# New places for the steps of a hand-ordered two-layer kernel, with fewer filler products

## The chip, the cores and the metric

One core of a Trainium2 chip. TensorE (PE, with PEld for its weight loads), VectorE (DVE), ScalarE (ACT), GpSimd (POOL) and the DMA queue of SyncE (SP) run side by side, each through its own list of instructions, and wait for each other on semaphores. The metric is the device time of one run in microseconds (us), median of several runs.

## The reference

Sixteen sequences of 256 tokens with 128 channels go through two layers, all in float32; cut to what matters:

```python
xn = layernorm(x)                                  # per token
q, k, v = xn @ Wq, xn @ Wk, xn @ Wv                # 16 query heads, 4 key/value heads, 64 wide
q, k = rope(q), rope(k)                            # pairs of even and odd columns turned
probs = softmax(where(causal, q @ k.T / 8, -1e30))
att = (probs @ v) @ Wo
y = square(relu(xn @ W_fc.T)) @ W_proj.T
for _ in range(5):                                 # spiking neuron, the same y five times
    reset = mem - 1 > 0
    mem = 0.9 * mem + y - reset
    spikes += mem - 1 > 0
x = x + att + spikes / 5

xn = layernorm(x)
h = layernorm(xn) * ln1_w + ln1_b
k, v, r = (mix(h, shift(h)) @ W.T for W in (Wk, Wv, Wr))     # shift: the token before
rwkv = sigmoid(r) * wkv(k, v)                      # a scan over the 256 tokens
x2 = xn @ short_W.T + rwkv @ att_Wo.T
g = layernorm(x2) * ln2_w + ln2_b
kv = square(relu(mix(g, shift(g)) @ ffn_Wk.T)) @ ffn_Wv.T
rwkv_block = x2 + sigmoid(mix(g, shift(g)) @ ffn_Wr.T) * kv
fourier = real(ifft(fft(xn) @ w_freq)) + bias      # one 128 x 128 matrix, built once
x = x + rwkv_block + fourier
```

## The kernel before

The 4096 tokens are worked through in eight chunks of 512 columns, two sequences each. Each engine walks a list of named steps; a step is the part of one piece of work that this engine does (`x2` on PE is two products, `x2` on ScalarE the copy of their result). A table gives each step a *place* on each engine's list, a number counted in score units: a chunk's attention is cut into 24 units of 512 columns of scores, in pairs (an even and an odd unit are the two halves of the 128 rows). `LAGS` gives the places of the steps of a unit relative to it, `EACH_SEQUENCE` and `EACH_CHUNK` those of the rest; a place above 24 puts the step into the next chunk's turn, so one turn of the loop works on three chunks at once (x2 and what follows it belong to two chunks back). `HEAD` and `TAIL` place the first and last chunk's steps apart; in the tail the last chunk is taken in halves (`@0`, `@1`). Sorting by place is all that sets the order:

```python
found.append((place - turn * NU, -turn, name))
return [(chunk, name) for place, chunk, name in sorted(found, key=lambda x: x[0])]
```

The turns are: start and first (the head and chunk 0), second, five turns of a hardware loop, last, and tail.

The steps that matter here, with their lines:

- `score` (L612, L617): a burst of products of rotated queries and keys and of the causal mask, for two units into the two s_banks. It waits until the exponentials of the pair before have been read out of them. The queries and keys are turned by the `rope0` to `rope4` steps (products L572 to L574, VectorE and GpSimd behind them, then DMAs of SP that place them).
- `top` (VectorE, L953) takes the row maxima, `exps` (ScalarE, L793) the exponentials and their sums, `rden` and `norm` (VectorE, GpSimd L1171) divide.
- `turn` (PE, L629) transposes the probabilities, `copy` (ScalarE, L809) brings them to SBUF, `weigh` (PE, L647) is the product with v, `leave` (ScalarE, L818) copies its result out.
- `V`, `fc0`, `fc1` (L572 to L574), `att` and `y` (L594) belong to the first layer; `k`, `v`, `r`, `my` (L568) to the second's time mix; `kk0` to `kk3`, `gr` (L568) and `kv0`, `kv1` (L594) to its channel mix. ScalarE's part of `kk` is the relu (L898), POOL's the square.
- `x2` is a product with short_W (L729) and one of rwkv with att_Wo (L731). The second waits for `rwkv`, which VectorE finishes at L1109 (`wkv7`). ScalarE copies the result to x_sb (L886), and `x2t` transposes it (L557).
- All these products but score, turn and weigh write into three w_banks in rotation; opening one waits for the reader of its use three back.
- `warm0` to `warm7` are fillers: `WARM[name]` products of the identity with itself into a bank that nobody reads (L564). Before, their numbers are 24, 2, 13, 15, 2, 1, 11 and 15; warm6 and warm7 stand in the head, the others in the tail.

## Time and profile before

| | |
|---|---|
| median of 3 runs | 731.57 us (730.88 to 732.97) |
| the profiled execution's own time | 733.5 us |
| its span in the trace | 731.7 us |
| mean granted clock of PE | 0.981 |
| PE busy | 677.4 us (93%) |
| VectorE, ScalarE, GpSimd busy | 497.3, 504.9, 484.6 us |

The profiled execution lies 1.93 us above the median. In a timeline a row is start, duration, engine and line, the operation with the tile it writes and those it reads, its shape, how many records stand in the row (`x8`), and in brackets the idle time ahead of it and what ended it. A float32 product leaves two records in the trace, a transposition one. The ends of products are modelled, so what a product takes from PE is read from its start to the next start. The table by stretch gives the stretch, its length, the busy time and instruction count of PE, PEld, DVE, ACT and POOL in this order, the granted clock of PE, the DMA share and GB/s.

### The profile page before, as it was taken

The numbers are of one execution on the slowest core, as the hardware profiler recorded it, in microseconds if no ns is written. First come the engines' busy times: TensorE is split into PE (matmuls) and PEld (weight loads), VectorE is DVE, ScalarE is ACT, GpSimd is POOL, SyncE is SP. The second block draws the span as 40 slices with busy tenths as digits, with TensorE's granted clock in tenths as the row PEclk, the third lists the DMA queues.
The fourth block names the chain that finished last, engine by engine and source line by source line (L and its number), as shares of the span: only waits on it lengthen the run. The fifth ranks groups of instructions, "written<-read, shape, count | busy, mean of one in ns | idle before, by whom it ended". The sixth has DMA issues, their size and how long they took to land. (4 is left out here: it accounts for less than half of the span.)

```text
span 731.7 us, 15238 instructions
## 1 busy us (share of the span) xinstructions
PE 677.4 (93%) x4416; PEld 472.1 (65%) x4416; DVE 497.3 (68%) x1211; ACT 504.9 (69%) x1619; POOL 484.6 (66%) x476
## 2 busy tenths in 40 slices
...
DMA packets 35464, 31.51 MB, mean 43 GB/s; under 512 B 6112, under 2 KB 32480, under 8 KB 35424
## 3 DMA queue, kind: packets, MB, share of 16 engines
...
## 5 line engine op out<-in xcount | busy, mean ns | idle before, releaser
L1171 POOL TENSOR_TENSOR probs<-probs,rden 128x512 f32<-128x512 f32 x192 | 205.6, 1080 | 110.0 <-DVE rden L1010 109.6
L793 ACT ACTIVATE probs<-s_bank,negmax 128x256 f32<-128x256 f32 (+1 forms) x512 | 207.7, 426 | 49.6 <-DVE negmax L953 49.6
L953 DVE TENSOR_REDUCE negmax<-s_bank 128x2 f32<-128x512 f32 (+1 forms) x192 | 123.4, 684 | 110.5 <-PE s_bank L617 110.5
L809 ACT ACTIVATE probsT<-t_bank 128x512 f32<-128x512 f32 x192 | 113.5, 617 | 40.1 <-PE t_bank L629 40.1
L612 PE MATMUL s_bank<-k_rot,q_rot 64*128 64x256 f32 (+1 forms) x1024 | 112.3, 350 | 10.2 <-ACT probs L793 6.3
L629 PE MATMUL t_bank<-ident,probs 128*128 128x128 f32 x768 | 114.4, 276 | 4.9 <-POOL probs L1171 4.8
L612 PEld LDWEIGHTS s_bank<-k_rot,q_rot 64*128 64x128 f32 x1024 | 77.6, 192 | 62.4 <-issue 44.1
L1178 POOL TENSOR_TENSOR direct<-direct,crossed 128x512 f32<-128x512 f32 x80 | 101.9, 1283 | 21.0 <-DVE crossed L1028 20.7
L629 PEld LDWEIGHTS t_bank<-ident,probs 128*128 128x128 f32 x768 | 90.4, 141 | 34.9 <-issue 16.7
L793 ACT ACTIVATION_READ_ACCUMULATOR probs<-s_bank,negmax 128x1 f32 x512 | 108.6, 212 | 0.0
L647 PE MATMUL o_bank<-probsT,v_sb 128*64 128x256 f32 (+1 forms) x640 | 104.6, 440 | 0.0
L1027 DVE TENSOR_TENSOR direct<-w_bank,rot 128x512 f32<-128x512 f32 x80 | 54.2, 678 | 22.8 <-PE w_bank L574 21.9
L1156 POOL TENSOR_TENSOR small<-small,m_half 128x2 f32<-128x2 f32 (+2 forms) x34 | 39.9, 1173 | 43.8 <-DVE small L940 43.1
L594 PE MATMUL w_bank<-o_T,wo 128*128 128x256 f32 x256 | 59.1, 380 | 0.1
L647 PEld LDWEIGHTS o_bank<-probsT,v_sb 128*64 128x64 f32 x640 | 37.7, 137 | 29.7 <-issue 14.7
L818 ACT ACTIVATE o_T<-o_bank 128x512 f32<-128x512 f32 x64 | 39.0, 610 | 22.9 <-PE o_bank L647 22.8
L1028 DVE TENSOR_TENSOR crossed<-w_bank,rot 128x512 f32<-128x512 f32 x80 | 54.3, 679 | 0.0
L594 PEld LDWEIGHTS w_bank<-o_T,wo 128*128 128x128 f32 x256 | 47.5, 190 | 6.7 <-issue 0.3
L1218 POOL TENSOR_TENSOR hid<-hid 128x512 f32<-128x512 f32 (+1 forms) x36 | 36.6, 1021 | 16.9 <-ACT hid L898 16.9
L617 PE MATMUL s_bank<-maskb,identb 128*128 128x256 bf16 (+1 forms) x192 | 45.4, 318 | 0.0
L572 PE MATMUL w_bank<-xnT,wq_upper 128*128 128x256 f32 x128 | 42.6, 333 | 0.0
L1010 DVE RECIPROCAL rden<-den 128x2 f32<-128x2 f32 (+1 forms) x192 | 28.1, 159 | 20.5 <-ACT probs L793 19.2
...
## 6 DMA issues: line engine op xcount, KB each, us to landing
q_rot<-direct SPq DMA_DIRECT2D x256, 64.0 KB, 2.0
...
```

What stands on the lines that cost most here:

```text
L594: ins = mm(w[:, cols], lhsT[:, f, :], rhs[:, f, cols], start=(f == 0), stop=(f == n - 1))
L612: mm(s_bank[(u + lane) % S_BUFS][:, i * nk:(i + 1) * nk], q, k_rot[rows, G, b * S:b * S + nk], start=(i == 0), stop=False, skip_group_chec ...
L617: mm(diag, identb[:], maskb[:].unsqueeze(1).broadcast_to([P, n, P]), start=False, stop=True, skip_group_check=True).then_inc(s_done, 1)
L629: ins = tr(t_bank[u % T_BUFS][:, dst * P:(dst + 1) * P], probs[:, u % P_BUFS, src * P:(src + 1) * P], W["ident"][:])
L647: ins = mm(o_bank[lane * D:lane * D + D, at * P:at * P + n], v_sb[:, b * 2 + kt, head:head + D], probsT[:, (u - 1 + lane) % PT_BUFS, kt * ...
L793: ins = act_fn(p[:, i, :], s[:, i, :], ACT.Exp, bias=negmax[:, u % S_BUFS, i:i + 1], accum_out=den[:, u % P_BUFS, i:i + 1])
L809: act_fn(probsT[:, u % PT_BUFS, :], t_bank[u % T_BUFS][:], ACT.Copy).then_inc(pt_done, 1)
L953: nc.vector.tensor_reduce(negmax[:, u % S_BUFS, 0:n], heads(s_bank[u % S_BUFS], n), AX_X, ALU.max, negate=True).then_inc(negmax_done, 1)
L1027: tt(direct[i % NR][:], w, W["rot"][:, 0, :].unsqueeze(1).broadcast_to([P, 2, S]), ALU.mult).then_inc(rope_prod, 1)
L1028: tt(crossed[i % 2][:, ::-1, :], w, W["rot"][:, 1:3, :], ALU.mult).then_inc(rope_prod, 1)
L1171: tt(p, p, rden[:, u % P_BUFS, 0:n].unsqueeze(2).broadcast_to([P, n, 512 // n]), ALU.mult).then_inc(normed_p, 1)
L1178: tt(direct[i % NR][:], direct[i % NR][:], crossed[i % 2][:], ALU.add).then_inc(rope_done, 2)
```

## The change

Every number in the five tables is set anew, and with them the order of the steps on all engines; and WARM's. No step is added or left out. One line of each kind:

```diff
-    PE: {"weigh": (-2.92, 5.005, 4.93, 3.51), "score": (0.01, 0.01, 0.01, 0.01), "turn": (3.08, 2.33, 2.99, 2.91)},
+    PE: {"weigh": (-3.31, 5.005, 5.005, 3.37), "score": (0.01, 0.01, 0.01, 0.01), "turn": (3.29, 2.54, 2.99, 2.72)},
...
-WARM = {"warm0": 24, "warm1": 2, "warm2": 13, "warm3": 15, "warm4": 2, "warm5": 1, "warm6": 11, "warm7": 15}
+WARM = {"warm0": 10, "warm1": 1, "warm2": 8, "warm3": 7, "warm4": 8, "warm5": 1, "warm6": 3, "warm7": 1}
```

PE's list in a loop turn, around the third burst (score4, the 128x256 row), before. The ISA and REGISTER_ALU rows only count; in this list a product is one row entry, not two records:

```order
L629 MATMUL t_bank<-ident,probs 128x128 x4
L313 REGISTER_ALU
L612 MATMUL s_bank<-k_rot,q_rot 128x256 x4
L617 MATMUL s_bank<-maskb,identb 128x2x128 x2
L729 MATMUL w_bank<-xn1T,short 128x512
L731 MATMUL w_bank<-rwkv,a_wo 128x512
L623 REGISTER_ALU
L629 MATMUL t_bank<-ident,probs 128x128 x4
L313 ISA
L557 MATMUL w_bank<-ident,x_sb 128x128 x4
```

and after:

```order
L629 MATMUL t_bank<-ident,probs 128x128 x8
L729 MATMUL w_bank<-xn1T,short 128x512
L731 MATMUL w_bank<-rwkv,a_wo 128x512
L313 REGISTER_ALU
L612 MATMUL s_bank<-k_rot,q_rot 128x256 x4
L617 MATMUL s_bank<-maskb,identb 128x2x128 x2
L313 ISA
L557 MATMUL w_bank<-ident,x_sb 128x128 x4
```

The burst has moved behind x2, and what stands between x2 and x2t is the burst instead of turn2, which now comes later; turn0 and turn1 (x8) stand together.

PE's list of a loop turn from score12 (the first 128x128 row) to score14, before:

```order
L612 MATMUL s_bank<-k_rot,q_rot 128x128 x8
L617 MATMUL s_bank<-maskb,identb 128x512 x2
L568 MATMUL w_bank<-gmixed,f_wk 128x512
L623 REGISTER_ALU
L629 MATMUL t_bank<-ident,probs 128x128 x8
L557 MATMUL w_bank<-ident,zh_tok 128x128 x4
...
L647 MATMUL o_bank<-probsT,v_sb 64x256 x4
...
L568 MATMUL w_bank<-gmixed,f_wk 128x512
...
L568 MATMUL w_bank<-gmixed,f_wr 128x512
...
L612 MATMUL s_bank<-k_rot,q_rot 128x128 x8
```

and after:

```order
L612 MATMUL s_bank<-k_rot,q_rot 128x128 x8
L617 MATMUL s_bank<-maskb,identb 128x512 x2
L568 MATMUL w_bank<-gmixed,f_wk 128x512
L557 MATMUL w_bank<-ident,zh_tok 128x128 x4
...
L629 MATMUL t_bank<-ident,probs 128x128 x4
...
L568 MATMUL w_bank<-gmixed,f_wk 128x512
L629 MATMUL t_bank<-ident,probs 128x128 x4
...
L568 MATMUL w_bank<-gmixed,f_wr 128x512
...
L647 MATMUL o_bank<-probsT,v_sb 64x256 x4
...
L612 MATMUL s_bank<-k_rot,q_rot 128x128 x8
```

The product with v (L647) now stands directly ahead of score14, and kk2 between turn10 and turn11. Shortly before this stretch, turn8 has changed places with `y`, so that y follows it; the same kind of move puts weigh17 ahead of score22.

ScalarE's list around exps14 and exps15 (the two 128x128 x4 rows), before; the two 128x512 L898 rows are the relus of kk2 and kk3:

```order
L898 ACTIVATE hid<-w_bank 128x512
L774 REGISTER_ALU
L903 ACTIVATE gate<-w_bank 128x512
L788 REGISTER_ALU
L793 ACTIVATE probs,den<-s_bank,negmax 128x128 x4
L774 REGISTER_ALU
L898 ACTIVATE hid<-w_bank 128x512
L788 REGISTER_ALU
L793 ACTIVATE probs,den<-s_bank,negmax 128x128 x4
L818 ACTIVATE o_T<-o_bank 128x4x128
```

and after:

```order
L898 ACTIVATE hid<-w_bank 128x512
L774 REGISTER_ALU
L903 ACTIVATE gate<-w_bank 128x512
L830 ACTIVATE xnT<-w_bank 128x256
L788 REGISTER_ALU
L793 ACTIVATE probs,den<-s_bank,negmax 128x128 x4
L788 REGISTER_ALU
L793 ACTIVATE probs,den<-s_bank,negmax 128x128 x4
L774 REGISTER_ALU
L898 ACTIVATE hid<-w_bank 128x512
L818 ACTIVATE o_T<-o_bank 128x4x128
```

kk3's relu has moved from between the two to behind both.

PE's list in the tail, from x2 of the last chunk's second half, before:

```order
L729 MATMUL w_bank<-xn1T,short 128x256
L731 MATMUL w_bank<-rwkv,a_wo 128x256
L564 MATMUL s_bank<-ident 128x128 x15
L557 MATMUL w_bank<-ident,x_sb 128x128 x2
L557 MATMUL w_bank<-ident,g_tok 128x128 x2
L564 MATMUL s_bank<-ident 128x128 x2
L568 MATMUL w_bank<-gmixed,f_wk 128x256
```

and after, from the fillers ahead of it:

```order
L564 MATMUL s_bank<-ident 128x128 x7
L729 MATMUL w_bank<-xn1T,short 128x256
L731 MATMUL w_bank<-rwkv,a_wo 128x256
L557 MATMUL w_bank<-ident,x_sb 128x128 x2
L557 MATMUL w_bank<-ident,g_tok 128x128 x2
L564 MATMUL s_bank<-ident 128x128 x8
L568 MATMUL w_bank<-gmixed,f_wk 128x256 x2
```

warm3 (L564, 15 and now 7 products) has moved from behind x2@1 to ahead of it, and warm4, behind gT@0, has grown from 2 products to 8.

In the head, warm6 and warm7 together fall from 26 products to 4, VectorE casts the weights of `fc` behind the first two maxima instead of ahead of them, and rope and load steps change places on all engines.

## Rows read from the trace of the kernel before

**Rows 1.** The table by stretch of the span; each clock is the mean granted in the stretch.
```profile
343.48:425.36 81.88, 80.20 (x527) 54.65 (x527) 60.53 (x147) 62.47 (x202) 60.25 (x58) 1.00 0.16 42
707.00:710.40 3.40, 3.09 (x12) 2.91 (x13) 0.25 (x1) 1.15 (x3) 0.73 (x1) 0.50 0.00 0
712.65:731.70 19.05, 11.68 (x50) 8.68 (x48) 5.41 (x17) 5.89 (x15) 7.41 (x12) 0.89 0.04 14
```

**Rows 2.** TensorE's timeline, from 345.97 to 351.55: start, duration, instruction.
```profile
345.97 1.14 PE L612 MATMUL s_bank<-k_rot,q_rot 64*128 64x256 f32 x8
...
347.27 1.02 PE L729 MATMUL w_bank<-xn1T,short 128*128 128x512 f32 x2
348.13 1.02 PE L731 MATMUL w_bank<-rwkv,a_wo 128*128 128x512 f32 x2
348.99 0.60 PE L629 MATMUL t_bank<-ident,probs 128*128 128x128 f32 x4
349.99 0.65 PE L557 MATMUL w_bank<-ident,x_sb 128*128 128x128 f32 x4 [0.40 <-ACT x_sb L886]
...
351.19 0.60 PE L629 MATMUL t_bank<-ident,probs 128*128 128x128 f32 x4
351.55 0.36 PE L572 MATMUL w_bank<-wv_upper,xnT 128*128 128x256 f32 x1
```

**Rows 3.** ScalarE's timeline at the same time.
```profile
349.27 0.60 ACT L886 ACTIVATE x_sb<-w_bank 128x512 f32<-128x512 f32 x1 [2.37 <-PE w_bank L731]
```

**Rows 4.** VectorE's timeline at the same time.
```profile
343.43 1.72 DVE L1101 RECIPROCAL quot<-quot 128x256 f32<-128x256 f32 x1
...
345.73 0.69 DVE L1109 SCALAR_TENSOR_TENSOR rwkv<-num,quot 128x512 f32<-128x512 f32 x1
```

**Rows 5.** TensorE's timeline, from 366 to 389.
```profile
366.14 1.08 PE L647 MATMUL o_bank<-probsT,v_sb 128*64 128x256 f32 x8
367.16 1.14 PE L612 MATMUL s_bank<-k_rot,q_rot 64*128 64x256 f32 x8
...
375.77 0.66 PE L629 MATMUL t_bank<-ident,probs 128*128 128x128 f32 x4
376.77 0.66 PE L629 MATMUL t_bank<-ident,probs 128*128 128x128 f32 x4 [0.34 <-POOL probs L1171]
...
379.77 1.02 PE L568 MATMUL w_bank<-gmixed,f_wr 128*128 128x512 f32 x2
380.87 1.16 PE L612 MATMUL s_bank<-k_rot,q_rot 64*128 64x128 f32 x16
...
388.20 1.13 PE L612 MATMUL s_bank<-k_rot,q_rot 64*128 64x256 f32 x8 [0.26 <-ACT probs L793]
```

**Rows 6.** ScalarE's timeline, from 372 to 387.
```profile
372.03 0.60 ACT L809 ACTIVATE probsT<-t_bank 128x512 f32<-128x512 f32 x1 [0.83 <-PE t_bank L629]
...
380.68 0.62 ACT L809 ACTIVATE probsT<-t_bank 128x512 f32<-128x512 f32 x1
...
386.16 0.60 ACT L898 ACTIVATE hid<-w_bank 128x512 f32<-128x512 f32 x1
```

**Rows 7.** TensorE's timeline in the tail, from 707 to 716.
```profile
707.31 1.22 PE L731 MATMUL w_bank<-rwkv,a_wo 128*128 128x256 f32 x2 [4.22 <-DVE rwkv L1109]
708.32 4.49 PE L564 MATMUL s_bank<-ident 128*128 128x128 f32 x30
712.65 0.38 PE L557 MATMUL w_bank<-ident,x_sb 128*128 128x128 f32 x2
...
715.68 0.70 PE L568 MATMUL w_bank<-gmixed,f_wk 128*128 128x256 f32 x2 [1.99 <-DVE gmixed L1117]
```

**Rows 8.** ScalarE's timeline in the tail.
```profile
708.56 0.38 ACT L886 ACTIVATE x_sb<-w_bank 128x256 f32<-128x256 f32 x1 [5.49 <-PE w_bank L731]
```

**Rows 9.** TensorE's timeline in the head, from 22 to 29.
```profile
22.66 1.16 PE L612 MATMUL s_bank<-k_rot,q_rot 64*128 64x128 f32 x16 [1.05 <-DMA q_rot<-direct]
...
28.25 2.08 PE L612 MATMUL s_bank<-k_rot,q_rot 64*128 64x128 f32 x16 [2.47 <-DMA q_rot<-direct]
```

More of the change, by code:

```diff
@@ L84 @@
+    SP: {"ln": 0.07, "rope0": 1.77, "rope1": 4.54, "rope2": 5.33, "rope3": 7.71, "rope4": 8.26},
 }
 EACH_CHUNK = {
-    PE: {"att0/0": 24.32, "att1/0": 24.91, "att0/1": 30.07, "att1/1": 30.28, "x1t": 32.57, "zhT": 37.92,
-          "zT": 40.16, "k": 42.2, "v": 45.31, "r": 45.93, "my": 46.26, "x2": 52.15, "x2t": 53.26, "gT": 57.78,
-          "kk0": 59.82, "kk1": 60.37, "kk2": 61.93, "gr": 61.99, "kk3": 63.07, "kv0": 64.37, "kv1": 64.85},
-    ACTS: {"x1t": 31.99, "x1n": 35.59, "zhT": 37.5, "zT": 39.96, "v": 44.97, "wkv2": 45.97, "r": 47.27,
-          "x2": 51.35, "x2t": 51.59, "x2n": 54.26, "gT": 58, "kk0": 58.71, "kk1": 59.95, "kk2": 61.85, "gr": 61.85,
-          "kk3": 62.36},
@@ L92 @@
[L92 to L97 removed]
+    PE: {"att0/0": 24.85, "att1/0": 24.98, "att0/1": 30.47, "att1/1": 31.35, "x1t": 32.26, "zhT": 36.54,
+          "zT": 40.15, "k": 42.81, "v": 45.75, "r": 45.81, "my": 46.17, "x2": 51.65, "x2t": 52.84, "gT": 57.48,
+          "kk0": 59.36, "kk1": 60.43, "kk2": 61.27, "gr": 61.95, "kk3": 62.7, "kv0": 64.75, "kv1": 65.06},
```

64 lines of the change are left out of this document (33 added, 31 removed), and 44 rows, old and new, of the table TAIL.

## The prediction

> **What bounds the kernel now.** I read the table by stages first. [rows 1] shows one loop chunk of 512 columns: 81.88 us, in which TensorE (PE) is busy 80.20 at a granted clock of 1.00, while VectorE, ScalarE and GpSimd have 60 to 62 us of work. The loop's five chunks agree within 0.01 us in that view, so a chunk is PE's own list of work plus 81.88 - 80.20 = 1.68 us of gaps, and a new order can win only these gaps, and what PE pays for going from one kind of product to another. Next I read PE's timeline of that chunk for the gaps, and the timelines of ScalarE and VectorE at the same times for what is late there. The last row of [rows 1] is the end of the program: 19.05 us with 11.68 of PE work, so there PE waits for others, and what counts is a chain through all engines. The middle row is 3.40 us at a clock of 0.50, the lower level of 1.2 GHz. The profiled execution has 733.5 us of its own (its span is 731.7); the median of the runs is 731.57, 1.93 below, so the sum is made against 733.5 and 1.93 is taken off.
>
> **The change part by part.** No instruction of the work is added or taken away; places move, and fillers fall from 83 to 39.
>
> *(a) The burst score4 goes behind x2.* Before, x2's two products are followed by four transpositions (turn2) and then by x2t, which needs x2 copied to SBUF by ScalarE; that copy runs 349.27 to 349.87 [rows 3]. In [rows 2] turn2 holds PE from 348.99 to 349.99, 1.00 us, where the same step turn3 holds it from 351.19 to 351.55, 0.36; the row of x2t gives 0.40 of the 0.64 to that copy. Now score4 stands between x2 and x2t. It takes 345.97 to 347.27, 1.30 us, and the copy is done 0.88 us after turn2 began, so the wait is covered. Gain 0.6 us a chunk; ends 0.4 (what the row names) and 0.64. On the other side score4 starts 1.7 us later (two products of 348.13 - 347.27 = 0.86); what reads it is ScalarE in the end, which idled 2.37 us ahead of the copy [rows 3], so that delay finds slack.
>
> *What x2 needs at the new place.* Its second product waits for rwkv on VectorE, which is done at 345.73 + 0.69 = 346.42 [rows 4]. That product began at 348.13; without score4 in front PE comes to it at 348.13 - 1.30 = 346.83. So 0.41 us of slack is left, and all that is behind x2 on PE (score4, x2t, the next projections) would be held up by a later rwkv. VectorE's list ahead of rwkv keeps its members, so I cost this at nothing; the cover is those 0.41 us, and each us beyond is paid in full.
>
> *(b) turn8 ahead of y, kk2 between turn10 and turn11.* Before, turn11 waits 0.34 us for GpSimd's normalised probabilities [rows 5], 1.00 us after turn10. Behind kk2 that wait is covered. But score14 can only start when exps13 is done, which is at 380.68, and score14 starts at 380.87 [rows 5, 6]: both engines are nearly level there. ScalarE gains as well: it idled 0.83 us for turn8 at 372.03 [rows 6], and turn8 no longer stands behind y. So the gain lies between 0 (ScalarE gives nothing back) and 0.8 (all of its idle). I take 0.4, near PE's own row of 0.34.
>
> *(c) kk3's relu goes behind exps15.* Before, ScalarE does it, 0.60 us, from 386.16, between exps14 and exps15 [rows 6]. score16 starts at 388.20 after 0.26 us of waiting for exps15 [rows 5], 7.33 us after score14. With the relu away exps15 ends up to 0.60 earlier. PE's own row there names only 0.26, but a turn ahead of it waits for the same stretch of ScalarE, through the probabilities. Ends 0 (something else holds score16) and 0.6; I take 0.5, nearer to ScalarE's row, since both waits go.
>
> *(d) A product with v in front of score14 and score22.* From a product with v to a burst takes 366.14 to 367.16, 1.02; from a projection (gr) to a burst 379.77 to 380.87, 1.10 [rows 5], where a product of the same size takes 0.86 before a transposition (348.13 to 348.99, [rows 2]). So going to a burst from a projection costs up to 0.24, which the new order does not pay at these two places; but then the product with v follows a projection and pays for entering. Ends 0 and 0.48; I take 0.1.
>
> A loop chunk thus loses 0.6 + 0.4 + 0.5 + 0.1 = 1.6 us, with 0.4 and 2.1 as its ends (not all of the upper ends can be had, since the gaps are 1.68 us and the switches 0.48). Five of them give 8.0. The last full chunk has all four, 1.6. The second has no x2 from two chunks back: 1.0. The first is set by its loads and the head.
>
> *Tail.* In [rows 7] x2's second product of the last half begins at 707.31, after 4.22 us of waiting for rwkv. Then come 30 records of fillers (708.32 to 712.65), and only then x2t, whose input was copied by 708.56 + 0.38 = 708.94 [rows 8]. Now these fillers (14 records, since 15 fillers were 30) stand ahead of that x2, under its wait of 4.22 us. So x2t starts 712.65 - 708.94 = 3.71 us earlier; I take 3.6, since a release takes something. The fillers behind the next transpositions grow from 4 records to 16; at 4.33/30 = 0.144 us a record that is 1.7 us, mostly inside the 1.99 us that PE waited at 715.68 for gmixed; I charge 0.4, up to 1.7 if they are slow. The tail then gives 3.6 - 0.4 = 3.2, ends 0 and 6 (the last would take the other waits of the tail with it). The other moves there I cost at nothing: they lie inside the 19.05 - 11.68 = 7.4 us in which PE is idle.
>
> *Head.* Fillers fall from 26 to 4, in front of score0. That burst waited 1.05 us for its rotated queries from a DMA at 22.66 all the same, and the next one 2.47 us at 28.25 [rows 9]; so the fillers were off the path: 0, and 1 us either way for the moved loads, casts and rope steps, which lie under those waits.
>
> Sum: 8.0 + 1.6 + 1.0 + 3.2 = 13.8. 733.5 - 13.8 = 719.7 for a profiled execution; less 1.93, 717.8 as the median.
>
> **A rule that speaks against it.** In [rows 1] the 3.40 us from 707.00 ran at 0.50, right behind the 4.22 us wait of [rows 7]. The Trainium skill ("TensorE: Matmul & The Clock Gate", section "HAM oscillation — how this bites in real kernels") says that a wait between groups of matmuls sends the engine back to its slow clock, so that the next group starts cold; by that rule the trace agrees, and taking fillers away is a risk. By the sum above it costs nothing, by the rule it would cost what the second rival gives.
>
> **The rivals.** *The waits move on* (b and c give nothing). ScalarE bounds the stretch from score12 to score16 on other work, since it was level with PE at score14 [rows 5, 6]; only (a), (d) and the tail stay. Seven chunks lose 0.9 each: 717.8 + 6.3 = 724.1. Against it: ScalarE has named idle time of 0.83 there.
>
> *The tail and the head run at the lower clock.* A burst takes 1.16 us at full clock and 2.08 where the clock was low (28.25, [rows 9]), 1.79 times. In the last 19.05 us PE works 11.68 at a mean clock of 0.89, that is about 0.78 of it at full speed: 11.68 x 0.78 x 0.79 = 7.2 us more, if all of it is on the path. 717.8 + 7.2 = 725.0. For it: the low clock of [rows 1], behind a wait that the fillers now no longer follow; against it: the 16 records ahead of kk0@0.
>
> *Slower: rwkv is late.* x2 now reaches rwkv with 0.41 us to spare, and from there PE stands still with score4 behind it. It decides from 13.8/6 = 2.3 us of standing a chunk (the five of the loop and the last), so 2.7 us of lateness; that is two reciprocals of 1.72 in the way [rows 4]. At 3.4 us late: 6 x 3.0 = 18.0 lost, 717.8 + 18.0 = 735.8. Against it: no VectorE step is added ahead of rwkv; for it: GpSimd's part of the numerator moves in its own list.
>
> *The change does nothing* (731.6): each gap covered opens another of the same length, as the chunk's other engines are 20 us below PE; that they have room speaks against it.
>
> **How the numbers follow.** The forecast 0.60, the waits moving on 0.15, the clock 0.10, rwkv late 0.07, nothing 0.05, better than my range 0.03. The time is that of the likeliest: 717.8. The range reaches down to 711, where each of the seven chunks loses 0.5 us more and the tail 3 more, and up to 727, past the first two rivals with 2 us for both in part; that holds about 0.84. A measurement tells 0.3% from no change, about 2.2 us. Faster by more than that 0.88 (0.60 + 0.15 + 0.10 + 0.03), within it 0.05, slower 0.07.
>
> **What the profile after would show.** Loop chunks of about 80.3 us. No wait of PE's x2t for the copy of x2 (a); no wait of turn11 for GpSimd, and score12 to score14 shorter by 0.4 (b); score14 to score16 about 6.8 instead of 7.33 (c); in the tail x2t right behind x2, and 21.2 us from that x2's second product to the end of the span instead of 731.7 - 707.31 = 24.4; first burst near 22.7 again (head). It is wrong if a loop chunk stays at 81.5 or more, if a row of x2's second product shows a wait for rwkv in the loop, or if the clock is at 0.50 for most of the last 18 us.

## The result and the profile after

The changed kernel takes 709.73 us (median of 4 runs, 709.2 to 711.51), beside 732.27 for the kernel before in the same rounds: a ratio of 0.9698, 95% interval 0.9672 to 0.9723. The forecast was 717.8 us, with a range of 711 to 727; the time lies 1.3 us below it. The direction was right, but the gain was 22 us and not 14. The profiled execution has a span of 709.7 us (711.51 of its own), so the two spans differ by 731.7 - 709.7 = 22.0 us.

Where it went is best read by the score bursts, since both kernels have the same 96 and each chunk starts with one. The lengths below are differences of the bursts' start times in the two traces:

| stretch | before | after | difference | forecast |
|---|---|---|---|---|
| start to the first burst | 22.66 | 22.58 | -0.1 | 0 |
| first chunk | 71.60 | 67.17 | -4.4 | 0 |
| second chunk | 75.29 | 72.85 | -2.4 | -1.0 |
| five loop chunks | 5 x 81.88 | 5 x 79.80 | -10.4 | -8.0 |
| last full chunk, to its last burst | 70.75 | 68.83 | -1.9 | -1.6 |
| last burst to the end | 82.02 | 79.29 | -2.7 | -3.2 |

So half of the miss lies in the first chunk, which I had written off. With the same order of steps the first two chunks and the tail differ from execution to execution by about 1 us (run 13), the loop chunks by less than 0.1. First the table by stretch of the kernel after (columns as in [rows 1]: length, busy us of PE, PEld, DVE, ACT and POOL, the granted clock of PE, and DMA):

```profile
322.23:401.99 79.76, 78.59 (x527) 54.34 (x527) 60.27 (x146) 62.33 (x201) 59.57 (x57) 1.00 0.16 43
22.60:31.40 8.80, 6.79 (x38) 5.43 (x40) 3.68 (x15) 3.50 (x17) 0.39 (x1) 0.50 0.36 98
31.40:36.90 5.50, 4.17 (x38) 3.15 (x36) 3.36 (x8) 4.82 (x21) 5.42 (x7) 1.00 0.02 4
677.20:686.70 9.50, 6.06 (x19) 4.44 (x20) 6.39 (x20) 1.02 (x3) 5.96 (x9) 0.50 0.00 0
```

and the stretch of the kernel before that answers to the second of these rows:

```profile
27.70:41.30 13.60, 9.69 (x46) 7.66 (x48) 5.83 (x20) 6.32 (x25) 8.74 (x10) 0.50 0.22 64
```

The reader is to see two things. A loop chunk (first row) has 78.59 us of PE work in 79.76, 1.17 us of gaps where [rows 1] had 1.68. So of the 2.1 us that a chunk gains only 0.51 are gaps; 1.61 are PE's busy time, at the same 527 records and the same clock: what PE takes to go from one kind of product to the next, and waits that a row hides, as turn2's 1.00 us in [rows 2] does. And the low clock, which in the kernel before lay over 27.70 to 41.30 with 9.69 us of PE work in it, lies after the change over 22.60 to 31.40, with 6.79 us of it, and what follows from 31.40 runs at 1.00. (The last row is the tail: there the clock is low for 9.5 us; in the profile before, the tail had its low stretches later, 707.00 to 710.40 [rows 1] and 717.20 to 720.60. More on that below.)

PE's timeline around the third burst of a loop chunk, after, as [rows 2]:

```profile
334.79 1.02 PE L729 MATMUL w_bank<-xn1T,short 128*128 128x512 f32 x2
335.65 1.02 PE L731 MATMUL w_bank<-rwkv,a_wo 128*128 128x512 f32 x2
336.60 1.14 PE L612 MATMUL s_bank<-k_rot,q_rot 64*128 64x256 f32 x8
...
337.90 0.60 PE L557 MATMUL w_bank<-ident,x_sb 128*128 128x128 f32 x4
338.25 0.36 PE L572 MATMUL w_bank<-xnT,wq_upper 128*128 128x256 f32 x1
```

x2t follows the burst without a wait (its row had 0.40 in [rows 2]). ScalarE's copy of x2 and its next step, x2t's own copy, as [rows 3]:

```profile
336.79 0.60 ACT L886 ACTIVATE x_sb<-w_bank 128x512 f32<-128x512 f32 x1 [0.97 <-PE w_bank L731]
338.53 0.60 ACT L859 ACTIVATE g_tok<-w_bank 128x512 f32<-128x512 f32 x1 [1.15 <-PE w_bank L557]
```

and the end of rwkv on VectorE, as [rows 4]:

```profile
334.58 0.69 DVE L1109 SCALAR_TENSOR_TENSOR rwkv<-num,quot 128x512 f32<-128x512 f32 x1
```

rwkv is done at 335.27 and PE takes it at 335.65, so 0.38 us of slack was left, where I had worked out 0.41. From score12 to score14, as [rows 5]:

```profile
364.30 0.60 PE L629 MATMUL t_bank<-ident,probs 128*128 128x128 f32 x4
...
365.59 0.60 PE L629 MATMUL t_bank<-ident,probs 128*128 128x128 f32 x4
366.03 1.06 PE L568 MATMUL w_bank<-gmixed,f_wr 128*128 128x512 f32 x2
367.02 1.08 PE L647 MATMUL o_bank<-probsT,v_sb 128*64 128x256 f32 x8
368.74 1.16 PE L612 MATMUL s_bank<-k_rot,q_rot 64*128 64x128 f32 x16 [0.64 <-ACT probs L793]
```

and ScalarE's copy of turn8 and its relu of kk3, as [rows 6]:

```profile
359.38 0.61 ACT L809 ACTIVATE probsT<-t_bank 128x512 f32<-128x512 f32 x1
...
374.91 0.72 ACT L898 ACTIVATE hid<-w_bank 128x512 f32<-128x512 f32 x1
```

The copy of turn8 does not wait any more (0.83 in [rows 6]), and score14 now waits 0.64 for ScalarE: that engine bounds it. The tail, as [rows 7]:

```profile
688.26 0.70 PE L731 MATMUL w_bank<-rwkv,a_wo 128*128 128x256 f32 x2 [0.55 <-DVE rwkv L1109]
689.43 0.44 PE L557 MATMUL w_bank<-ident,x_sb 128*128 128x128 f32 x2 [0.47 <-ACT x_sb L886]
690.19 0.44 PE L557 MATMUL w_bank<-ident,g_tok 128*128 128x128 f32 x2 [0.32 <-ACT g_tok L782]
690.47 1.95 PE L564 MATMUL s_bank<-ident 128*128 128x128 f32 x16
692.60 1.13 PE L568 MATMUL w_bank<-gmixed,f_wk 128*128 128x256 f32 x4 [0.18 <-DVE gmixed L1117]
```

x2t comes 1.17 us behind x2's second product (5.34 before), and from that product to the end of the span it is 709.70 - 688.26 = 21.4 us, forecast 21.2, before 24.4. The head, as [rows 9]:

```profile
22.58 2.08 PE L612 MATMUL s_bank<-k_rot,q_rot 64*128 64x128 f32 x16 [5.86 <-DMA q_rot<-direct]
...
27.64 0.58 PE L572 MATMUL w_bank<-xnT,wfc_upper 128*128 128x256 f32 x1 [2.01 <-DVE wfc_rest L984]
...
30.50 1.59 PE L612 MATMUL s_bank<-k_rot,q_rot 64*128 64x128 f32 x16
...
32.96 0.44 PE L557 MATMUL w_bank<-ident,x_tok 128*128 128x128 f32 x2 [0.34 <-ACT x_tok L782]
...
36.87 1.14 PE L612 MATMUL s_bank<-k_rot,q_rot 64*128 64x256 f32 x8
```

### The profile page after: what moved, and what is told of

Read it like the earlier page. It is cut to its first block and busy times, and to the rows that moved or that the text cites. A ratio compares the mean times of both kernels' runs of the same rounds, so it can differ in the third digit from the quotient of the medians.

```text
span 709.7 us, 15072 instructions
## 1 busy us (share of the span) xinstructions
PE 657.7 (93%) x4328; PEld 459.8 (65%) x4328; DVE 495.6 (70%) x1211; ACT 504.7 (71%) x1619; POOL 480.2 (68%) x476
## 5 line engine op out<-in xcount | busy, mean ns | idle before, releaser
L809 ACT ACTIVATE probsT<-t_bank 128x512 f32<-128x512 f32 x192 | 115.5, 627 | 18.6 <-PE t_bank L629 18.6
L793 ACT ACTIVATION_READ_ACCUMULATOR probs<-s_bank,negmax 128x1 f32 x512 | 114.1, 223 | 0.0
L629 PE MATMUL t_bank<-ident,probs 128*128 128x128 f32 x768 | 111.7, 274 | 2.0 <-POOL probs L1171 2.0
L629 PEld LDWEIGHTS t_bank<-ident,probs 128*128 128x128 f32 x768 | 88.9, 140 | 24.7 <-issue 19.2
L647 PE MATMUL o_bank<-probsT,v_sb 128*64 128x256 f32 (+1 forms) x640 | 104.6, 440 | 0.3
L647 PEld LDWEIGHTS o_bank<-probsT,v_sb 128*64 128x64 f32 x640 | 37.7, 137 | 38.2 <-issue 23.8
L594 PE MATMUL w_bank<-o_T,wo 128*128 128x256 f32 x256 | 59.1, 379 | 0.0
L594 PEld LDWEIGHTS w_bank<-o_T,wo 128*128 128x128 f32 x256 | 47.4, 190 | 6.5
L1218 POOL TENSOR_TENSOR hid<-hid 128x512 f32<-128x512 f32 (+1 forms) x36 | 34.7, 970 | 20.6 <-ACT hid L898 19.9
```

The lines of the kernel that those rows point to most:

```text
L594: ins = mm(w[:, cols], lhsT[:, f, :], rhs[:, f, cols], start=(f == 0), stop=(f == n - 1))
L629: ins = tr(t_bank[u % T_BUFS][:, dst * P:(dst + 1) * P], probs[:, u % P_BUFS, src * P:(src + 1) * P], W["ident"][:])
L647: ins = mm(o_bank[lane * D:lane * D + D, at * P:at * P + n], v_sb[:, b * 2 + kt, head:head + D], probsT[:, (u - 1 + lane) % PT_BUFS, kt * ...
L793: ins = act_fn(p[:, i, :], s[:, i, :], ACT.Exp, bias=negmax[:, u % S_BUFS, i:i + 1], accum_out=den[:, u % P_BUFS, i:i + 1])
L809: act_fn(probsT[:, u % PT_BUFS, :], t_bank[u % T_BUFS][:], ACT.Copy).then_inc(pt_done, 1)
```

## The experiments

Thirteen runs follow. The lengths in their tables are again differences of burst starts in each kernel's trace. Where a time is set beside the changed kernel's, that is its 709.73 us of other rounds (710.27 in the rounds of runs 12 and 13); the kernel before took between 731.96 and 732.61 us in all of them, so a difference of times under 1 us says little, and the lengths decide.

**1. The head's fillers put back into the changed kernel.**

```diff
-WARM = {"warm0": 10, "warm1": 1, "warm2": 8, "warm3": 7, "warm4": 8, "warm5": 1, "warm6": 3, "warm7": 1}
+WARM = {"warm0": 10, "warm1": 1, "warm2": 8, "warm3": 7, "warm4": 8, "warm5": 1, "warm6": 11, "warm7": 15}
```

> The changed kernel with the head's 26 fillers of before (warm6 11, warm7 15) instead of 4. The first chunk, from its first score burst to the second chunk's first, took 71.60 us before and 67.17 after the change; I had forecast no difference there. Theory A, the clock: the fillers kept the clock high up to the first burst, where PE waits anyway, and moved the low stretch (27.71 to 41.36 before, 21.19 to 31.43 after) into the dense work behind the second burst. By it the low stretch ends near 40 again, the first chunk takes 69.5 to 71.6, and the kernel is 2.5 to 4.5 us slower than the changed one. Theory B, the order: the first chunk is faster for its new places alone. By it the first chunk stays at 67.2 within 0.4 and the time at that of the changed kernel within 1 us.

Measured: 714.12 us (713.7 to 714.18), 4.4 above the changed kernel; first chunk 70.97. The table by stretch and PE's timeline of this kernel:

```profile
22.50:27.70 5.20, 2.96 (x28) 2.36 (x29) 2.31 (x4) 2.94 (x17) 0.00 (x0) 1.00 0.33 82
34.60:41.30 6.70, 6.00 (x26) 5.42 (x28) 3.17 (x7) 4.13 (x19) 5.57 (x6) 0.50 0.04 11
```

```profile
22.51 1.16 PE L612 MATMUL s_bank<-k_rot,q_rot 64*128 64x128 f32 x16 [0.94 <-DMA q_rot<-direct]
...
26.43 0.39 PE L572 MATMUL w_bank<-xnT,wfc_upper 128*128 128x256 f32 x1 [2.22 <-DVE wfc_rest L984]
...
28.57 2.08 PE L612 MATMUL s_bank<-k_rot,q_rot 64*128 64x128 f32 x16 [0.24 <-issue]
...
33.87 0.44 PE L557 MATMUL w_bank<-ident,x_tok 128*128 128x128 f32 x2 [2.42 <-ACT x_tok L782]
...
39.87 1.65 PE L612 MATMUL s_bank<-k_rot,q_rot 64*128 64x256 f32 x6
```

The fillers do what they are there for: up to 27.70 the clock is 1.00. But the first burst gains nothing by it, since it starts at 22.51 when the rotated queries come (22.58 with 4 fillers). Then PE waits 2.22 and 2.42 us, the clock is low behind each of these waits, and 34.60 to 41.30 runs at 0.50 with 6.00 us of work in it. The fifth row, score4 (cut off at 41.30, after 6 of its 8 records), starts at 39.87; with 4 fillers it started at 36.87. Theory A holds: in the new order the 22 fillers alone cost 3.8 us in the first chunk (3.4 against the slowest profile with the changed kernel's head, 67.61 in run 5).

**2. Fewer head fillers in the kernel before.**

```diff
-WARM = {"warm0": 24, "warm1": 2, "warm2": 13, "warm3": 15, "warm4": 2, "warm5": 1, "warm6": 11, "warm7": 15}
+WARM = {"warm0": 24, "warm1": 2, "warm2": 13, "warm3": 15, "warm4": 2, "warm5": 1, "warm6": 3, "warm7": 1}
```

> The kernel before with 4 fillers in the head (warm6 3, warm7 1) instead of 26, nothing else. Theory A (clock): the low stretch moves ahead to about 21 to 31 us, the first chunk falls from 71.60 to 67.5 to 69.5 us and the kernel is 2 to 4 us faster than before. Theory B (order): the first chunk stays at 71.6 within 0.4, the time at that of before within 1 us.

Measured: 731.19 us (730.65 to 733.11, 10 runs), ratio 0.9983 (0.9973 to 0.9993), 1.4 us faster than the 732.61 of before in the same rounds. The first chunk takes 69.45 us. PE's timeline:

```profile
22.82 2.08 PE L612 MATMUL s_bank<-k_rot,q_rot 64*128 64x128 f32 x16 [6.12 <-DMA q_rot<-direct]
...
29.26 1.16 PE L612 MATMUL s_bank<-k_rot,q_rot 64*128 64x128 f32 x16 [1.18 <-ACT probs L793]
...
33.32 0.44 PE L557 MATMUL w_bank<-ident,x_tok 128*128 128x128 f32 x2 [2.36 <-ACT x_tok L782]
...
38.61 1.14 PE L612 MATMUL s_bank<-k_rot,q_rot 64*128 64x256 f32 x8
```

The second burst now runs at full speed (1.16 us in its row, 2.08 in [rows 9]), and score4 comes at 38.61. The direction is theory A's, the size in the first chunk (2.15) at its lower end, and of the whole time a little under it. The reason stands in the third row: here PE waits 2.36 us again ahead of the second sequence's transposition, and a second low stretch follows behind it, 34.34 to 37.75.

**3. The order of the head alone.** The whole table HEAD of before in the changed kernel, the fillers as after; the lines shown are PE's and VectorE's.

```diff
-          "rope4/0": -2.98, "warm7": -2.34, "warm6": -1.96, "fc0/0": 0.97, "fc1/0": 1.59, "y/0": 4.01,
...
-          "rope2/0": -3.29, "rope3/0": -2.97, "cut2": -2.91, "rope4/0": -0.13, "cut3": -0.04},
...
+          "rope4/0": -3.45, "warm6": -0.54, "warm7": -0.31, "fc0/0": 0.37, "fc1/0": 1.83, "y/0": 6.22,
...
+          "rope2/0": -4.83, "rope3/0": -4.71, "rope4/0": -2.96, "cut2": -2.47, "cut3": -1.21},
```

> The changed kernel with the places of the table HEAD from before (the order of the first chunk's own steps and loads on all engines), but the few fillers of after. Theory A (clock): the first chunk stays within 1 us of the changed kernel's 67.17. Theory B (order): it goes back to 70.5 to 71.6 and the kernel is 3.5 to 4.5 us slower than the changed one.

Measured: 711.99 us (711.26 to 713.0), first chunk 68.38. That is 1.2 us above the changed kernel's 67.17, between the two theories and nearer to A. By the rows the clock is in it again: with HEAD of before, PE waits 2.33 us ahead of the transposition and the clock is low a second time (34.62 to 38.04). After the change the weights of fc are cast later, so PE reaches its second burst only at 30.50, and the wait ahead of the transposition shrinks to 0.34 (above). The transposition itself comes at the same time (33.05 in run 3, 32.96 after); what differs is the clock of the work behind it, and score4 comes at 38.53 instead of 36.87.

So of the first chunk's 4.4 us, by this path, 2.15 are the fillers (71.60 to 69.45), 1.07 the tables for all chunks (to 68.38), 1.2 the head's order (to 67.17). The parts are no more exact than the executions: run 4 below has the head and the loop tables of before, and its first chunk takes 70.84, from which the fillers' part is 1.4. And they depend on the path: taken out last (run 1) the same fillers are worth 3.8, and the orders together 0.6 (71.60 to 70.97).

**4. The tail alone, in the kernel before.** The whole table TAIL of after and its tail fillers; two places of the table and the fillers as examples.

```diff
-          "x2t@0": 29, "x2@1": 30.65, "warm3": 31.42, "x2t@1": 33.57, "gT@0": 34.52, "warm4": 34.59,
...
+          "my@1": 29.83, "warm3": 30.31, "x2@1": 31.79, "x2t@1": 35.08, "gT@0": 35.64, "warm4": 36.1,
...
-WARM = {"warm0": 24, "warm1": 2, "warm2": 13, "warm3": 15, "warm4": 2, "warm5": 1, "warm6": 11, "warm7": 15}
+WARM = {"warm0": 10, "warm1": 1, "warm2": 8, "warm3": 7, "warm4": 8, "warm5": 1, "warm6": 11, "warm7": 15}
```

> The kernel before with the table TAIL and the tail's fillers of after, the rest as before. From the last score burst to the end of the span took 82.02 us before and 79.29 after. If the tail's gain is its own (fillers no longer between x2 and x2t of the last half), this part takes 79.0 to 79.6 us and the kernel is 2.3 to 3.2 us faster than before, with loop chunks of 81.88. If it came from the loop's order, which leaves other work to the tail, it takes 81.5 to 82.5 and the time is that of before within 1 us.

Measured: 729.39 us (727.84 to 730.25), ratio 0.9954 (0.9935 to 0.9972), 3.2 us faster than before; last burst to the end 79.53, loop chunks 81.88. The tail's gain is its own.

**5. kk3's relu put back between the two exps** (ScalarE's table).

```diff
-          "gr": 61.47, "kk3": 62.24},
+          "gr": 61.47, "kk3": 62.0},
```

> The changed kernel with ScalarE's relu of kk3 put back between exps14 and exps15. If my term (c) is what shortened score14 to score16 (7.34 before, 6.75 after in a loop chunk), that stretch returns to 7.2 to 7.4 us and the kernel is about 6 x 0.5 = 3 us slower than the changed one (five loop chunks and the last). If another move made the gain, the stretch stays at 6.7 to 6.8 and the time within 1 us.

Measured: 713.02 us (712.62 to 714.94), 3.3 above the changed kernel. The table is that of a loop chunk for this and the following kernels, where a stretch differs:

| stretch | before | after | run 5 | run 6 | run 7 | run 8 | run 11 |
|---|---|---|---|---|---|---|---|
| score2 to score4 | 5.69 | 7.40 | 7.40 | 5.68 | 9.45 | 7.40 | 7.40 |
| score4 to score6 | 7.47 | 5.12 | 5.13 | 7.27 | 5.13 | 5.13 | 5.12 |
| score6 to score8 | 8.86 | 8.86 | 8.86 | 9.25 | 8.86 | 8.86 | 8.86 |
| score10 to score12 | 6.06 | 6.01 | 6.01 | 6.01 | 6.01 | 6.01 | 6.06 |
| score12 to score14 | 7.65 | 7.28 | 7.27 | 7.28 | 7.27 | 7.27 | 7.65 |
| score14 to score16 | 7.34 | 6.76 | 6.92 | 6.76 | 6.76 | 6.76 | 6.76 |
| score16 to score18 | 8.76 | 8.54 | 8.94 | 8.54 | 8.55 | 8.54 | 8.55 |
| score20 to score22 | 5.90 | 5.71 | 5.71 | 5.71 | 5.71 | 5.91 | 5.71 |
| score22 to the next chunk | 6.06 | 6.01 | 6.01 | 6.01 | 6.01 | 6.01 | 6.06 |
| whole chunk | 81.88 | 79.80 | 80.36 | 80.61 | 81.85 | 80.00 | 80.27 |

The relu costs 0.56 us a chunk, as term (c) had it, but only 0.16 of it before score16 and 0.40 behind it, at score18. From score14 to score16 its 6.92 us lies between what the two theories gave. I had looked at one stretch too few: the gain of (c) shows in both.

**6. Other work than the burst between x2 and x2t** (PE's table).

```diff
-          "zT": 40.15, "k": 42.81, "v": 45.75, "r": 45.81, "my": 46.17, "x2": 51.65, "x2t": 52.84, "gT": 57.48,
+          "zT": 40.15, "k": 42.81, "v": 45.75, "r": 45.81, "my": 46.17, "x2": 52.02, "x2t": 53.3, "gT": 57.48,
```

> The changed kernel with PE's order score4, x2, rope2, turn2, x2t instead of x2, score4, x2t, rope2, turn2: the burst is back ahead of x2, and other work of about the same length covers ScalarE's copy of x2. If my term (a) is a wait that any work can cover, score2 to score6 stays at 12.5 us a loop chunk and the time within 1 us of the changed kernel. If the burst itself has to stand there, the stretch returns to 13.1 and the kernel is 3.5 to 4 us slower.

Measured: 714.96 us (714.47 to 716.82); a chunk loses 0.8 (table). Both theories miss (score2 to score6 takes 12.95, and the kernel is 5.2 us slower). Other work covers the copy of x2 as well, so x2t itself does not wait. But x2 stands behind the burst again: its first product starts 1.29 us after score4 (337.85), where after the change it starts 1.81 us ahead of it. So x2t comes later, and ScalarE takes x2t's copy ahead of exps4. That copy, and the burst after next, score6, in this kernel:

```profile
341.35 0.60 ACT L859 ACTIVATE g_tok<-w_bank 128x512 f32<-128x512 f32 x1 [0.90 <-PE w_bank L557]
```

```profile
343.82 1.14 PE L612 MATMUL s_bank<-k_rot,q_rot 64*128 64x256 f32 x8 [0.37 <-ACT probs L793]
```

The copy starts 4.79 us behind score4's start (336.56); after the change it is 1.93 (336.60 to 338.53). So exps4 and exps5 come late, score6 waits 0.37 for them, and more is lost further on. So the burst's move does two things: it covers one wait, and it lets x2, and with it the next step on ScalarE's list, come earlier. No run tries the two apart.

**7. rwkv made late** (VectorE's table).

```diff
-          "wkv7": 50.31, "x2s": 53.27, "gmix": 59.4, "kv1": 65.06, "fin": 69.95},
+          "wkv7": 51.9, "x2s": 53.27, "gmix": 59.4, "kv1": 65.06, "fin": 69.95},
```

> The changed kernel with VectorE's last step of rwkv (wkv7) behind the pair of products of rope0/1 (0.66 + 0.68) and one rden, some 1.4 us later. The slower rival said that x2 has 0.41 us of slack at its new place and that each us beyond is paid in full: by it a wait of 0.9 to 1.1 us for rwkv shows ahead of x2's second product in each loop chunk and the kernel is about 6 us slower than the changed one. If later bursts have slack of their own behind a late x2, the wait shows but is given back, and the loop chunk grows by under 0.5 us; if the slack is larger than I read, no wait shows.

Measured: 723.65 us (722.52 to 724.32), 13.9 above the changed kernel; a chunk loses 2.05, all of it between score2 and score4. x2's second product on PE, the end of rwkv on VectorE, and what GpSimd did at that time:

```profile
341.71 1.13 PE L731 MATMUL w_bank<-rwkv,a_wo 128*128 128x512 f32 x2 [1.78 <-DVE rwkv L1109]
```

```profile
340.03 1.63 DVE L1109 SCALAR_TENSOR_TENSOR rwkv<-num,quot 128x512 f32<-128x512 f32 x1
```

```profile
339.46 1.65 POOL L1178 TENSOR_TENSOR direct<-direct,crossed 128x512 f32<-128x512 f32 x1 [0.19 <-DVE crossed L1028]
```

The wait is there and is paid in full, as the rival had it. It is nearly twice as long as I expected, mostly because the last product of rwkv took 1.63 us instead of 0.69: both its inputs are in SBUF, and it ends 0.55 us after GpSimd's step, which began before it, is over (339.46 + 1.65 = 341.11, 340.03 + 1.63 = 341.66). The Trainium skill ("SBUF — State Buffer", section "Who interferes with whom") says that a VectorE instruction with two SBUF inputs and a GpSimd instruction that reads SBUF exclude each other; by that rule the step would end 0.69 us behind GpSimd's, and the trace nearly agrees with its 0.55. At its old place GpSimd stood idle beside it (1.93 us up to 335.44 in the trace after), and it took 0.69.

**8. The products with v not directly in front of the bursts.**

```diff
-    PE: {"weigh": (-3.31, 5.005, 5.005, 3.37), "score": (0.01, 0.01, 0.01, 0.01), "turn": (3.29, 2.54, 2.99, 2.72)},
+    PE: {"weigh": (-3.31, 5.005, 4.93, 3.37), "score": (0.01, 0.01, 0.01, 0.01), "turn": (3.29, 2.54, 2.99, 2.72)},
-          "zT": 40.15, "k": 42.81, "v": 45.75, "r": 45.81, "my": 46.17, "x2": 51.65, "x2t": 52.84, "gT": 57.48,
+          "zT": 40.15, "k": 42.81, "v": 45.75, "r": 46.008, "my": 46.17, "x2": 51.65, "x2t": 52.84, "gT": 57.48,
```

> The changed kernel with the products with v (weigh9, weigh17) moved one step ahead, so that the projections gr and r stand directly in front of score14 and score22 as before the change. By my term (d) a loop chunk grows by about 0.1 us. More closely: ScalarE bounds score14 (0.64 us of wait for exps13 after the change), so nothing there, and 0.1 to 0.2 at score20 to score22 (5.71 after, 5.90 before): 0.7 to 1.4 us in all. If what stands in front of a burst doesn't matter, 0.

Measured: 710.97 us (710.14 to 711.9), loop chunk 80.00 against 79.80: 0.2 a chunk, all of it at score22, and nothing at score14, which ScalarE bounds. So the products with v in front of the bursts, the first line of the change's diff, are worth 1.0 us in the five loop chunks.

**9. An early load of the second sequence.** The experiments on the head showed what it waits for: SP issues that load only behind the first sequence's rope DMAs. In HEAD of the changed kernel:

```diff
-          "rope4/0": -2.98, "warm7": -2.34, "warm6": -1.96, "fc0/0": 0.97, "fc1/0": 1.59, "y/0": 4.01,
+          "rope4/0": -2.98, "warm7": -2.34, "warm6": -1.96, "fc0/0": 0.97, "fc1/0": 1.59, "xnT/1": 1.7, "rope0/1": 1.8, "y/0": 4.01,
-    ACTS: {"lna/0": -13.34, "xnT/0": -7.75, "V/0": -4.64, "fc0/0": 0.94, "fc1/0": 1.48, "y/0": 3.2, "dft0": 6.98,
+    ACTS: {"lna/0": -13.34, "xnT/0": -7.75, "V/0": -4.64, "lna/1": -0.15, "fc0/0": 0.1, "fc1/0": 0.12, "xnT/1": 0.15, "y/0": 3.2, "dft0": 6.98,
-          "rope2/0": -3.29, "rope3/0": -2.97, "cut2": -2.91, "rope4/0": -0.13, "cut3": -0.04},
+          "rope2/0": -3.29, "rope3/0": -2.97, "cut2": -2.91, "rope4/0": -0.13, "ln/1": -0.128, "cut3": -0.125, "xnT/1": 0.87},
-    SP: {"load0": -12.81, "load1": 2.79, "load3": 4.74, "load4": 11.54, "load2": 17.12},
+    SP: {"load0": -12.81, "ln/1": -12, "load1": 2.79, "load3": 4.74, "load4": 11.54, "load2": 17.12},
```

> The changed kernel with the head set anew around the second sequence: its tokens are loaded ahead of the first rope's DMAs (SP) instead of behind all twenty, normalised ahead of the first exponentials, transposed and taken into rope0/1 ahead of score2; the cast of fc's weights stands ahead of the first maxima again. After the change that load was issued at 26.79 us and PE reached the transposition at 32.96, so the head waited for it. If that load bounds the first chunk, score4 comes at 33 to 35 us instead of 36.87 and the kernel is 2 to 4 us faster than the changed one. If the exponentials behind score2 bound it, or the low stretch moves behind into dense work, score4 stays at 36 to 38 and the time within 1 us.

Measured: 707.96 us (707.84 to 709.34); score4 at 35.75, first chunk 66.21. Less than the load's theory said: the tokens are there early, but in its trace score4 still waits 2.01 us for the exponentials.

**10. Fillers ahead of x2 in the tail**, in the kernel of run 9.

```diff
-          "k@1": 24.43, "warm2": 24.94, "my@0": 25.07, "v@1": 25.26, "r@1": 25.52, "x2@0": 26.22, "x2t@0": 29.13,
+          "k@1": 24.43, "warm2": 25.9, "my@0": 25.07, "v@1": 25.26, "r@1": 25.52, "x2@0": 26.22, "x2t@0": 29.13,
-WARM = {"warm0": 10, "warm1": 1, "warm2": 8, "warm3": 7, "warm4": 8, "warm5": 1, "warm6": 3, "warm7": 1}
+WARM = {"warm0": 10, "warm1": 1, "warm2": 13, "warm3": 7, "warm4": 8, "warm5": 1, "warm6": 3, "warm7": 1}
```

> The run with the early load, and in the tail 13 fillers (warm2) directly ahead of x2 of the last chunk's first half, instead of 8 that stand five steps earlier. After the change the clock is low from 676.55 to 686.79, behind 3.06 us without work on PE ahead of that x2. My second rival said that the tail loses to a low clock. If it does, the low stretch is shorter or gone and the part from the last score burst to the end takes 0.7 to 1.5 us less than the changed kernel's 79.29. If VectorE's chain to rwkv bounds the tail there, the clock is higher and that part stays within 0.4 us of the early-load run's.

Measured: 709.31 us (708.18 to 710.07), last burst to the end 78.06 us; run 9 without it has 78.07. Its table by stretch and PE's rows:

```profile
677.10:683.80 6.70, 4.31 (x15) 3.41 (x16) 5.54 (x17) 0.77 (x2) 3.61 (x6) 0.50 0.00 0
```

```profile
671.51 3.06 PE L564 MATMUL s_bank<-ident 128*128 128x128 f32 x26
675.26 0.70 PE L729 MATMUL w_bank<-xn1T,short 128*128 128x256 f32 x2 [0.68 <-DVE fin L1126]
```

The low stretch is as long as in run 9 (677.00 to 683.83, there 676.54 to 683.37), behind the fillers as before, so the run did not take it away, and neither theory is decided by it. That the part is 1.2 us below 79.29 is not the fillers' doing, since run 9 has it without them. The rows of waits name VectorE's chain (x2's second product, at 679.02, waited 3.06 us for rwkv); run 13 shows that this is the bound.

**11. y ahead of turn8 again** (PE's table).

```diff
-          "rope4": 7.8, "fc1": 9.6, "y": 11.2},
+          "rope4": 7.8, "fc1": 9.6, "y": 10.95},
```

> The changed kernel with y ahead of turn8 on PE (and ahead of turn20), as before the change. My term (b) gave 0.4 us a chunk to two moves together: turn8 ahead of y, which lets ScalarE start copy8 earlier, and kk2 between turn10 and turn11. Score10 to score14 took 13.71 before and 13.29 after. If ScalarE's start is what counts, it returns to 13.6 to 13.8 and the kernel is 2 to 3 us slower than the changed one; if the cover of turn11 is what counts, it stays at 13.3 and the time within 1 us.

Measured: 714.76 us (713.9 to 716.5). score10 to score14 takes 13.71, to the hundredth that of before, with kk2 still between turn10 and turn11. ScalarE's copy of turn8 waits as in [rows 6]:

```profile
361.16 0.60 ACT L809 ACTIVATE probsT<-t_bank 128x512 f32<-128x512 f32 x1 [0.83 <-PE t_bank L629]
```

All of term (b) is ScalarE's idle time; the cover of turn11, which I had named first, is worth nothing. The time is 5.0 us above the changed kernel's, more than the 2 to 3 expected; the trace accounts for 2.8 of it in the loop chunks and the last (0.47 and 0.4 each), and the rest lies where executions differ.

**12. The early load, a shorter chain**, from the kernel of run 9.

```diff
-          "rope4/0": -2.98, "warm7": -2.34, "warm6": -1.96, "fc0/0": 0.97, "fc1/0": 1.59, "xnT/1": 1.7, "rope0/1": 1.8, "y/0": 4.01,
+          "rope4/0": -2.98, "warm7": -2.34, "warm6": -1.96, "fc0/0": 0.97, "fc1/0": 1.59, "xnT/1": 1.7, "y/0": 4.01,
-    ACTS: {"lna/0": -13.34, "xnT/0": -7.75, "V/0": -4.64, "lna/1": -0.15, "fc0/0": 0.1, "fc1/0": 0.12, "xnT/1": 0.15, "y/0": 3.2, "dft0": 6.98,
+    ACTS: {"lna/0": -13.34, "xnT/0": -7.75, "V/0": -4.64, "lna/1": -0.15, "fc0/0": 0.94, "fc1/0": 1, "xnT/1": 1.05, "y/0": 3.2, "dft0": 6.98,
-          "rope2/0": -3.29, "rope3/0": -2.97, "cut2": -2.91, "rope4/0": -0.13, "ln/1": -0.128, "cut3": -0.125, "xnT/1": 0.87},
+          "rope2/0": -3.29, "rope3/0": -2.97, "cut2": -2.91, "rope4/0": -0.13, "ln/1": -0.128, "cut3": -0.125, "xnT/1": 1.85},
```

> The early-load kernel with ScalarE's relus and its copy for the second sequence behind exps1 instead of ahead of it, and rope0/1 on PE behind score2 instead of ahead. With the early load score2 began at 30.46 us, right when exps1 was done (30.3), and exps1 had stood behind 1.64 us of those three steps; score4 then waited 2.01 us for exps3. If that chain bounds the head, score2 comes at 28.7 to 29.3, score4 at 34.0 to 35.0, and the kernel is 1 to 1.7 us faster than with the early load. If the low stretch now reaches past score2, nothing is gained.

Measured: 707.41 us (706.34 to 708.59), ratio 0.9657 (0.9635 to 0.9678). The load on SP's queue after the change, the same in this kernel, and PE's rows of this kernel:

```profile
26.79 0.46 SPq L493 DMA_DIRECT2D x_tok<-in_x_rows  x1
```

```profile
7.69 0.38 SPq L493 DMA_DIRECT2D x_tok<-in_x_rows  x1
```

```profile
27.78 0.38 PE L557 MATMUL w_bank<-ident,x_tok 128*128 128x128 f32 x2
28.90 1.16 PE L612 MATMUL s_bank<-k_rot,q_rot 64*128 64x128 f32 x16 [0.74 <-ACT probs L793]
...
34.20 1.14 PE L612 MATMUL s_bank<-k_rot,q_rot 64*128 64x256 f32 x8 [1.06 <-ACT probs L793]
```

score2 at 28.90 and score4 at 34.20, as the chain's theory had them; the first chunk takes 64.56 us, 1.65 less than in run 9. The times differ by only 0.55 us, in other rounds; this profile has the second chunk at 72.72, that of run 9 at 71.61.

**13. The changed kernel again, in the same rounds as run 12.**

> The changed kernel itself once more, on the same chip in the same rounds. By the theory that the low stretch in the second chunk differs from execution to execution with the same order, its second chunk takes either 72.8 us (with 3.41 us at the low clock) or 71.6 (with none), while the loop chunks stay at 79.8 within 0.05; its time stays at 709 to 711 us. The early-load kernels should be 1 to 3.5 us below it.

Measured: 710.27 us (709.32 to 712.52), ratio 0.9705 (0.968 to 0.973). First chunk 67.26, second 72.73, loop chunks 79.8. Run 12 is 2.9 us below it: the fastest version of this study.

The second chunk is not the same in each execution, with the same order. It took 75.29 us in the profile of before, 74.48 and 74.20 in runs 2 and 4; with the new order 72.7 to 72.9 in seven profiles and 71.6 to 71.8 in four (runs 5, 8, 9 and 10), which had no low clock there. (Run 11, with its slower place of y, took 72.46, without a low clock too.) Run 5 has the changed kernel's order on every engine up to there, so the order is not what decides. So some 1 us of the 2.4 in the table is an execution's chance and not the change. The first chunk varies less: 67.17 to 67.61 with the changed kernel's head (the profile after, runs 5 to 8 and 13), 71.60 and 70.84 with that of before (the profile before and run 4).

The tail varies too. Run 13 has its low clock at 679.12 to 685.95, the profile after at 676.55 to 686.79; x2's second product in the second half starts at the same time in both:

```profile
688.26 0.70 PE L731 MATMUL w_bank<-rwkv,a_wo 128*128 128x256 f32 x2 [0.95 <-DVE rwkv L1109]
```

It waits for rwkv, 0.95 us here and 0.55 in the profile after. VectorE on its side waits for GpSimd until 680.44, and from there to rwkv's end at 688.20 it has no row with a wait:

```profile
680.44 0.43 DVE L1105 SCALAR_TENSOR_TENSOR num<-tanh_r,num 128x256 f32<-128x256 f32 x1 [2.93 <-POOL num L1204]
```

So VectorE's chain bounds the place, and the low clock of PE costs nothing there. A second low stretch stands in the profile after and not in run 13 (first after, then run 13):

```profile
697.03:700.44 3.41, 3.39 (x9) 2.86 (x10) 0.72 (x1) 1.04 (x3) 1.73 (x3) 0.50 0.00 0
697.03:700.44 3.41, 3.20 (x15) 2.73 (x16) 0.72 (x1) 1.32 (x4) 2.63 (x5) 1.00 0.01 2
```

This one is paid: the last chunk's final eight records (L594) start at 704.24 in the one and at 703.01 in the other. From the last burst to the end it is 79.3 us in the profile after and 78.05 to 78.09 in six of the eleven profiles with the new order and this tail (runs 5, 7, 8, 9, 12 and 13).

## Why the prediction was right or wrong

The measured time is the case better than my range, to which I had given 0.03.

**The step that failed is the head:** "so the fillers were off the path: 0". They were off the path as work, and the waits behind them (1.05 and 2.47 us in [rows 9]) showed that. But they set where PE's clock is low. With 26 fillers the clock stayed at 1.00 through the first burst, which waits for a DMA anyway, and fell at the next waits, so that the low stretch lay over work that PE has in one piece; with 4 it fell ahead of the first burst, and was back at 31.43. Run 1 shows it with the head's fillers alone changed (3.8 us of the first chunk), run 2 from the other side (2.15, or 1.4 against run 4's first chunk). I had the row that should have told it: the 2.08 us of the burst at 28.25 in [rows 9], which the text used only to price the low clock. The rest of the first chunk (1.07 and 1.2 us, run 3) is the new order, for which I had put "1 us either way".

**My second rival had the rule and the wrong sign.** It said that fewer fillers leave head and tail at the low clock. In the tail that came: 677.20 to 686.70 ran at 0.50 behind 3.06 us without work. But behind it PE waits for rwkv, so it cost nothing; only the second low stretch is paid, with 1.2 us (run 13), where the rival had 7.2 for the end of the program. In the head the low stretch moved to where PE waits, and the same mechanism spoke for the change. The Trainium skill ("TensorE: Matmul & The Clock Gate", section "HAM oscillation — how this bites in real kernels") says that groups of products with waits between them start cold again; by that rule the traces agree, in run 1 above all, where the clock was low behind waits of 2.22 and 2.42 us.

**(a)** right in size: 13.16 to 12.52 us from score2 to score6, 0.64. The slack of x2's second product was 0.38 (0.41 forecast), and run 7 shows that what goes beyond it is paid in full; so the slower rival was real and only not met. Run 6 adds what I had not seen: how early x2 stands counts too, through x2t's copy on ScalarE's list; what each of the two is worth, no run tells.

**(b)** right in size (0.42 from score10 to score14, forecast 0.4), for the second of my two reasons only (run 11).

**(c)** mis-sized by the stretch behind it: 0.58 from score14 to score16 as forecast (0.5), and 0.22 more from score16 to score18. Run 5 gives 0.56 for the relu by itself, so about 0.2 of the 0.8 is from other moves in these two stretches; which ones, no run tells.

**(d)** 0.2 a chunk instead of 0.1 (run 8), all at score22. With 0.64, 0.42, 0.58, 0.22 and 0.19, and 0.04 at the chunk's end, a loop chunk comes to 2.08 (but for rounding) instead of 1.6.

**Second chunk:** forecast 1.0, measured 2.4, of which about 1 is chance (runs 2, 4 and 13). The 1.0 was also added up wrongly: kk2 and kk3 belong to two chunks back as x2 does, so the second chunk has neither, and (c) could give nothing there. From score14 to score16 it takes 6.94 and 6.91 us in runs 2 and 4 and 6.92 in run 13, with one low stretch of the clock in each. What it did gain lies elsewhere, most from score12 to score14 (7.64 and 7.63 to 6.84); which move gave it, no run tells.

**Tail:** forecast 3.2; 2.7 in the two profiles, and 3.2 in run 4's times. From x2's second product to the end it was 24.4 us before, 21.4 in the profile after, and 20.2 in runs 4 and 13, which lack the second low stretch: 4.2 less. There the two terms show: x2t starts 4.17 us earlier behind that product (5.34 to 1.17), where I had 3.6, and the longer fillers behind it, for which I had charged 0.4, end before gmixed is there.

**The first rival** (the waits move on) did not come: score14 is bound by ScalarE, as it said, but ScalarE itself had become earlier, since it no longer idles 0.83 us for turn8; score10 to score14 is 0.42 us shorter by it (run 11).
